# Graph block: down products' last chunks in block order, node statistics in three parts, the last ReLU in VectorE's add, the gate products spread among the tile pairs

## The chip, the cores and the metric

The kernel runs on one core of a Trainium2 chip. A core has five engines with queues of their own: PE (TensorE, matmul), ACT (ScalarE), DVE (VectorE), POOL (GpSimd) and SP (which issues the transfers). Each takes its instructions strictly in the order of the program, and waits at semaphores that the others raise. The metric is the time of one execution on the device, in microseconds.

## What is computed

One block of a graph network over N = 1250 nodes with D = 512 features and 41,250 edges. The part that the change touches, cut from the reference:

```python
for l in range(2):
    agg = jax.ops.segment_sum(x[src], dst, num_segments=n)
    h = x + agg
    h = _prelu(h @ conv_W1[l].T + conv_b1[l], conv_a[l])
    h = h @ conv_W2[l].T + conv_b2[l]
    mean = h.mean(axis=0)                       # over all 1250 nodes
    var = ((h - mean) ** 2).mean(axis=0)
    h = (h - mean) * jax.lax.rsqrt(var + BN_EPS) * bn_gamma[l] + bn_beta[l]
    x = jax.nn.relu(h)
...
x = x0 + gnn(xn) + mix(xn)
y = _layernorm(x)
gh = relu(y @ gfc1_w.T + gfc1_b)
g = (gh @ gfc2_w.T + gfc2_b).mean(over the nodes)
# g mixes eight experts into the two weights of the last feed-forward part
```

The statistics of a feature need its values for all nodes, so nothing after them can begin before the last product of that feature is done; the mean of the gate needs all nodes again.

## The kernel before

The nodes lie in T = 10 tiles of P = 125; two tiles are a chunk (CH = 250 columns, J = HT = 5 chunks, also called pairs). The 512 features lie in KB = 4 blocks of 128 partitions. Weights and activations are split into a high and a low float16 part and every product takes three passes over four blocks (`passes`, L454), so a product of one chunk and one block is 12 matmuls.

In a layer, PE computes `up` (natural tiles, L454), the sum over the edges (`gather`, L612) and `down` (`transposed`: for each chunk j the four blocks m, L454). ACT takes each down product out of its bank into `gnn_t` (`r2` in memory, L973), DVE takes its statistics (bn_stats, L1438 and L1444). After the last chunk the features are closed in two parts (`BN_PARTS`: blocks 0 to 2, then block 3): aggregate (L1447), square root on ACT (`deviations`, L774), four small operations on DVE (L1451 to L1454). In layer 0 ACT then makes the high part of the next input (`high_in1`, L958) and DVE the low part (`low_in1`, L1413 and L1418), for which the first `up1` matmuls on PE wait. In layer 1 ACT scales, shifts and rectifies `gnn_t` (`relu_chunk`, L951), PE flips each tile to natural order (L518), DVE adds it to `x` (L1478) and takes the statistics of the LayerNorm (L1148, L1136), ACT normalizes (L784), PE flips it back (L508), ACT and DVE split it (L790, L1126), and PE computes the gate products (L454) of which ACT sums the rectified values (L1016).

Two rows `rows` of the last LayerNorm are merged from eight experts by two matmuls (L680) over `tvrow`, on PE behind all of `down1`. `tvrow` is loaded by SP, whose order at this place is the same in both kernels:

```python
            sp.wait_ge(w_split, len(WEIGHTS) - 1)
            sp.dma_start(stage[:, :], dram["w_ffn"]).then_inc(got_wm, 16)

            sp.wait_ge(tmp_free, KB + KB * J * L)
            sp.dma_start(tvrow, dram["tv_rows"]).then_inc(got_tvrow, 16)
```

`w_split` reaches that count when POOL has split the gate's weight (L1639, four operations), for which ACT has made the high part (`high_weight("gate")`, L756) behind the outputs of chunk 1 of `down1`. `tmp_free` is raised by POOL ahead of that split. The DMA lines in the profile are L406 and L409.

Of the kernel before, what the change touches and what calls it, by code (L numbers as in the profile page):

```python
# [23 lines left out]
ALU = mybir.AluOpType  # L24
# [5 lines left out]
P = 125  # L30
T = N // P
# [25 lines left out]
TURN = {"xn": 0, "mix": HT, "bn": HT + 1, "x2": HT + 1 + 2 * L, "out": 2 * HT + 1 + 2 * L}  # L57
BN_PARTS = ((0, KB - 1), (KB - 1, KB))
# [87 lines left out]
def gps_block(nc, dram):  # L146

    with ExitStack() as ctx:
# [273 lines left out]
        def _(pe):  # L422
# [46 lines left out]
            def transposed(phase, w, mov, ready=None, chunks=J):  # L469

                with pe.Fori(0, chunks) as j:
                    if ready:
                        ready(j)
                    product_chunk(phase, w, mov, j, bass.ts(j, CH))
# [158 lines left out]
            def layers(general):  # L633

                for layer in range(L):
# [17 lines left out]
                    transposed(f"down{layer}", weight(f"down{layer}"), a_t,  # L653
                               ready=lambda j: pe.wait_ge(tmp_free, KB + 20 * layer + KB * j + KB))
# [21 lines left out]
            pe.wait_ge(got_tvrow, 32)  # L676
            for r in range(2):

                wait_bank(pe, "x", "rows", r, r)
                nc.tensor.matmul(bank("x", r)[0:P, :], ones[0:E, 0:P], tvrow[:, r, :], start=True, stop=True  # L680
                                 ).then_inc(full["x"], 1)
# [58 lines left out]
        def _(act):  # L740
# [207 lines left out]
            def relu_chunk(layer, chunk, lo=0, hi=KB):  # L948

                for m in range(lo, hi):  # L950
                    nc.scalar.activation(gnn_t[:, m, chunk], gnn_t[:, m, chunk], ACT.Relu, bias=bn_shift[:, m:m + 1],  # L951
                                         scale=bn_scale[:, m:m + 1]).then_inc(layer_out, 1)

# [7 lines left out]
            for layer in range(L):  # L961
# [9 lines left out]
                def down_out(j, m):  # L971
                    wait_full(act, "t", f"down{layer}", KB * j + m)
                    nc.scalar.activation(gnn_t[:, m, j * CH:(j + 1) * CH], bank("t", m), ACT.Identity,  # L973
                                         bias=col("b2", KB * layer + m), scale=1 / (S_W * S_H)).then_inc(free["t", "act"], 1)

                for j in range(J - 1):
                    for m in range(KB):
                        down_out(j, m)
                    if layer == 0 and j < 3:
# [7 lines left out]
                turn = TURN["bn"] + 2 * layer  # L987
                for m in range(KB - 1):
                    down_out(J - 1, m)
                deviations(0, KB - 1, turn, rows_=128)  # L990
                down_out(J - 1, KB - 1)
# [787 lines left out]
```

## Time and profile before

| | |
|---|---|
| median of 3 runs | 531.12 us (530.38 to 532.21) |
| the profiled execution | 531.56 us, of which its span on the core 529.8 us |
| PE busy | 478.6 us, 90% of the span |
| DVE, ACT, POOL busy | 323.4, 251.7, 166.1 us |

The span is the time between the first and last instruction on the core; 1.8 us of the execution lie around it. PE is the busiest engine, so what matters is where it stands idle or runs at the lower of its two clocks, and which work it does that others hide.

### The profile page before, as it was taken

The numbers are of one execution on the slowest core, as the hardware profiler recorded it, in microseconds if no ns is written. First come the engines' busy times: TensorE is split into PE (matmuls) and PEld (weight loads), VectorE is DVE, ScalarE is ACT, GpSimd is POOL, SyncE is SP. The second block draws the span as 40 slices with busy tenths as digits, with TensorE's granted clock in tenths as the row PEclk, the third lists the DMA queues.
The fourth block names the chain that finished last, engine by engine and source line by source line (L and its number), as shares of the span: only waits on it lengthen the run. The fifth ranks groups of instructions, "written<-read, shape, count | busy, mean of one in ns | idle before, by whom it ended". The sixth has DMA issues, their size and how long they took to land.

```text
span 529.8 us, 10016 instructions
## 1 busy us (share of the span) xinstructions
PE 478.6 (90%) x3589; PEld 363.3 (69%) x3589; DVE 323.4 (61%) x737; ACT 251.7 (48%) x526; POOL 166.1 (31%) x176
## 2 busy tenths in 40 slices
PE   2989999997997997997999995999999978989893
PEld 1767558875764665664899993668999857866641
DVE  4667698746969855863453536644333376439777
ACT  4778334137451345153235553534336377743344
POOL 1469154003039103033124990002321323303502
PEclk9989999999999989998899997999999957999998
DMA  8602001200102002002100001000000295000015
GB/s 245 188 2 79 1 12 70 81 1 29 51 2 80 2 1 79 2 6 84 74 0 0 2 1 58 1 0 1 0 0 1 83 396 240 1 0 1 1 41 153
DMA packets 5245, 27.42 MB, mean 52 GB/s; under 512 B 1036, under 2 KB 1161, under 8 KB 3544
## 3 DMA queue, kind: packets, MB, share of 16 engines
q1 hardware_dynamic: 5208, 26.92, 14.7%
q8 instruction: 24, 0.39, 0.3%
q14 instruction: 13, 0.11, 0.1%
HBM read 24.36 MB, written 2.56 MB: 51 GB/s over the span
## 4 chain that ended last, share of the span: by engine, by line
PE 73%; DVE 13%; ACT 9%; issue 3%; POOL 1%; DMA 1%; SPq 0%; ACTq 0%; DVEq 0%
PE ps L454 45%; PE ps L612 17%; PE ps L443 5%; PE ps L704 2%; PE ps L508 2%; DVE r L1126 1%; PE ps L440 1%; ACT wslot L756 1%; DVE r L1578 1%; PE ps L518 1%; DVE stat L1148 1%; DVE r L1590 1%; POOL late L1631 1%; DVE r L1568 1%; ACT late L864 1%
## 5 line engine op out<-in xcount | busy, mean ns | idle before, releaser
L454 PE MATMUL ps<-r,wslot 128*128 128x250 f16 x840 | 97.7, 277 | 4.4 <-DVE r L1126 4.3
L454 PEld LDWEIGHTS ps<-r,wslot 128*128 128x128 f16 x840 | 83.1, 100 | 16.9 <-DVE r L1126 5.9
L612 PE MATMUL ps<-late,r 125*128 (+1 forms) x800 | 89.7, 274 | 3.8 <-issue 3.8
L612 PEld LDWEIGHTS ps<-late,r 125*128 125x128 f16 x800 | 78.8, 99 | 15.0 <-issue 4.5
L1639 POOL TENSOR_TENSOR wslot<-stage,wslot 128x512 f16<-128x512 f32 x32 | 39.4, 1261 | 155.7 <-ACT wslot L756 155.7
L454 PE MATMUL ps<-wslot,r 128*125 128x512 f16 x300 | 69.4, 382 | 0.0
L454 PE MATMUL ps<-wslot,late 128*125 128x512 f16 x240 | 56.3, 389 | 6.3 <-DVE late L1418 5.9
L1667 POOL TENSOR_TENSOR late<-ohs,late 128x250 f16<-128x250 f32 x40 | 25.6, 651 | 99.2 <-ACT late L929 99.2
L454 PEld LDWEIGHTS ps<-wslot,r 128*125 128x125 f16 (+1 forms) x300 | 39.4, 137 | 22.2 <-issue 2.3
L454 PE MATMUL ps<-late,wslot 128*128 x480 | 51.5, 270 | 0.0
L454 PEld LDWEIGHTS ps<-wslot,late 128*125 128x125 f16 x240 | 32.8, 140 | 25.2 <-issue 7.5
L767 ACT ACTIVATE late<-ps 125x500 f16<-125x500 f32 x25 | 14.7, 587 | 74.0 <-PE ps L443 74.0
L454 PEld LDWEIGHTS ps<-late,wslot 128*128 128x128 f16 x480 | 46.7, 97 | 4.5
L1399 DVE TENSOR_SCALAR ohs<-ohs,cols 128x250 f32<-128x250 f32 x40 | 16.1, 405 | 48.3 <-ACT ohs L924 48.3
L924 ACT ACTIVATE ohs<-ps,bias_a 128x250 f32<-128x250 f32 x40 | 18.5, 466 | 37.1 <-PE ps L612 29.9
L1127 DVE SCALAR_TENSOR_TENSOR r<-ps,r 125x512 f16<-125x512 f32 (+1 forms) x30 | 20.4, 684 | 22.7 <-ACT r L780 14.9
L780 ACT ACTIVATE r<-ps 125x512 f16<-125x512 f32 x20 | 12.0, 599 | 39.1 <-PE ps L454 39.1
L1107 DVE TENSOR_TENSOR ohs<-iota,sources 125x2048 f16<-125x2048 f16 x25 | 30.4, 1218 | 0.1
L1438 DVE BATCH_NORM_STATS2 stat<-r x32 | 13.3, 421 | 26.4 <-ACT r L973 26.4
L443 PE MATMUL ps<-ohs 125*128 125x80 f16 x400 | 28.4, 205 | 0.9 <-DVE ohs L1117 0.8
L443 PEld LDWEIGHTS ps<-ohs 125*128 125x128 f16 x400 | 21.9, 99 | 10.0 <-issue 6.7
L973 ACT ACTIVATE r<-ps,cols 128x250 f32<-128x250 f32 x40 | 18.3, 465 | 19.4 <-PE ps L454 19.4
(181 smaller groups left out, 745.3 us busy)
## 6 DMA issues: line engine op xcount, KB each, us to landing
late<-in_tv SPq DMA_DIRECT2D x2, 4096.0 KB, 17.5
x<-in_x SPq DMA_DIRECT2D x5, 448.0 KB
out<-r SPq DMA_DIRECT2D x10, 224.0 KB
stage<-in_w_up SPq DMA_DIRECT2D x2, 1024.0 KB, 5.8
stage<-in_w_down SPq DMA_DIRECT2D x2, 1024.0 KB, 4.7
stage<-in_w_lin SPq DMA_DIRECT2D x1, 1024.0 KB, 6.5
stage<-in_w_k SPq DMA_DIRECT2D x1, 1024.0 KB, 4.8
stage<-in_w_q SPq DMA_DIRECT2D x1, 1024.0 KB, 4.9
```

Source lines behind the costliest of these rows:

```text
L443: mm_ = nc.tensor.matmul(ps[:, 6 + slot, bass.ds(at[c], SPAN)], oh_s[:, slot, c, :], oh_d[:, slot, c, :], start=False, stop=(c == WC - 1))
L454: last = nc.tensor.matmul(out, stat_(hs, b), mov(hm, b), start=start and n == 0, stop=stop and n == 3 * blocks - 1)
L612: last = nc.tensor.matmul(bank("t", m), u_nat[layer][:, p, h, m * 128:(m + 1) * 128], counts(h)[:, chunk], start=(start and h == 0 and p = ...
L767: nc.scalar.activation(adj[:, :, w * WIN:(w + 1) * WIN], ps[0:P, 6 + w % 2, 0:WK].rearrange("p (d h) -> p h d", h=T), ACT.Copy, accum_out= ...
L924: nc.scalar.activation(act_tmp[:, m, :], bank("t", m), ACT.Identity, bias=bias_a[:, KB * layer + m:KB * layer + m + 1], scale=S_H / S_X).t ...
L973: nc.scalar.activation(gnn_t[:, m, j * CH:(j + 1) * CH], bank("t", m), ACT.Identity, bias=col("b2", KB * layer + m), scale=1 / (S_W * S_H) ...
L1107: nc.vector.tensor_tensor(oh_s[:, slot].rearrange("p c (s r) -> p c s r", r=RUN), iota_s.unsqueeze(1).to_broadcast([P, WC, 128 // RUN, RUN ...
L1127: return nc.vector.scalar_tensor_tensor(out, src, scale, hi, ALU.mult, ALU.subtract)
L1399: nc.vector.tensor_scalar(negative[:, q, :], act_tmp[:, q, :], 0.0, col("conv_a", layer), ALU.min, ALU.mult).then_inc(neg_ready, 1)
L1438: ins = nc.vector.bn_stats(bn_stat[:, m, bass.ts(j, 6)], gnn_t[:, m, bass.ts(j, CH)])
L1639: last = nc.gpsimd.tensor_tensor(wslot[:, i % SLOTS, 1, k, :], stage[:, k * D:(k + 1) * D], wslot[:, i % SLOTS, 0, k, :], ALU.subtract)
L1667: nc.gpsimd.tensor_tensor(a_t[:, 1, m, chunk], act_tmp[:, m, :], a_t[:, 0, m, chunk], ALU.subtract).then_inc(tmp_free, 1)
```

## The change

**Down products.** Chunks 0 to 2 stay in the loop over chunks. The last two chunks are taken block by block: (block 0, chunk 3), (block 0, chunk 4), (block 1, chunk 3) and so on (`DOWN`, eight products behind number `ENDS` = 12). In layer 1 the two matmuls over `tvrow` stand on PE between product 11 and product 12, with their wait for the load.

**Node statistics.** `BN_PARTS` has three parts: blocks 0 and 1, block 2, block 3. DVE puts the statistics of the next part and the first chunk of the last part among them. ACT takes five outputs of the tail ahead of the first square root.

**ReLU.** `relu_chunk` on ACT is gone. In layer 1 DVE scales and shifts `gnn_t` (`scaled_chunk`), and its add to `x` takes the maximum with zero on the way. The merge of `rows` on DVE moves ahead of the tail of `down1` (`ln_rows`).

**Gate.** The gate products of pair g now follow as soon as pair g is split, with the flips of pairs g + 1 and g + 3 among them.

```diff
-TURN = {"xn": 0, "mix": HT, "bn": HT + 1, "x2": HT + 1 + 2 * L, "out": 2 * HT + 1 + 2 * L}
-BN_PARTS = ((0, KB - 1), (KB - 1, KB))
+TURN = {"xn": 0, "mix": HT, "bn": HT + 1, "x2": HT + 1 + 3 * L, "out": 2 * HT + 1 + 3 * L}
+BN_PARTS = ((0, 2), (2, 3), (3, 4))
+BY_CHUNK = J - 2
+DOWN = [(_m, _j) for _j in range(BY_CHUNK) for _m in range(KB)] + [(_m, _j) for _m in range(KB) for _j in range(BY_CHUNK, J)]
+ENDS = KB * BY_CHUNK
...
+            def down(layer):
+                w = weight(f"down{layer}")
+                with pe.Fori(0, BY_CHUNK) as j:
+                    pe.wait_ge(tmp_free, KB + KB * J * layer + KB * j + KB)
+                    product_chunk(f"down{layer}", w, a_t, j, bass.ts(j, CH))
+                if layer:
+                    pe.wait_ge(got_tvrow, 32)
+                    for r in range(2):
+                        wait_bank(pe, "x", "rows", r, r)
+                        nc.tensor.matmul(bank("x", r)[0:P, :], ones[0:E, 0:P], tvrow[:, r, :], start=True, stop=True
+                                         ).then_inc(full["x"], 1)
+                for i, (m, j) in enumerate(DOWN):
+                    if i >= ENDS:
+                        pe.wait_ge(tmp_free, KB + KB * J * layer + KB * j + KB)
+                        product(f"down{layer}", i, i % KB, w, m, a_t, slice(j * CH, (j + 1) * CH))
...
             wait_weight(pe, "gate")
-            for g in range(HT + 2):
-                for t in (2 * g, 2 * g + 1):
-                    if g < HT:
-                        flip_tile_to_nat("y", "gnn", gnn_t, t, lambda m: pe.wait_ge(layer_out, KB * g + m + 1))
-                for t in (2 * g - 2, 2 * g - 1):
-                    if 1 <= g <= HT:
-                        pe.wait_ge(ln_done, T + T + t + 1)
-                        flip_tile_to_t("x", "x2", x2_nat, t)
-                if g >= 2:
-                    wait_done(pe, "x", "x2", 2 * g - 2)
-                    product_chunk("gate", weight("gate"), x2_t, g - 2, slice((g - 2) * CH, (g - 1) * CH))
+            flip_gnn(0)
+            flip_gnn(1)
+            flip_x2(0)
+            flip_gnn(2)
+            for g in range(HT):
+                wait_done(pe, "x", "x2", 2 * g + 2)
+                for m in range(KB):
+                    product("gate", KB * g + m, m, weight("gate"), m, x2_t, slice(g * CH, (g + 1) * CH))
+                    if m == 1 and g + 1 < HT:
+                        flip_x2(g + 1)
+                if g + 3 < HT:
+                    flip_gnn(g + 3)
...
+                down_out(ENDS, ENDS + 5)
+                deviations(0, 2, turn, rows_=128)
+                down_out(ENDS + 5, ENDS + 6)
+                if layer == 0:
+                    act.wait_ge(norm_ready, turn + 1)
+                    high_in1(0, 0, 2)
+                deviations(2, 3, turn + 1, rows_=128)
+                down_out(ENDS + 6, ENDS + 8)
...
+            normalize_x2(0)
+            high_x2(0)
+            for g in range(HT):
                 if g + 1 < HT:
-                    relu_chunk(L - 1, slice((g + 1) * CH, (g + 2) * CH))
...
+                    normalize_x2(g + 1)
+                gate_out(g, 0, 2)
+                if g + 1 < HT:
+                    high_x2(g + 1)
+                gate_out(g, 2, KB)
...
+                if layer:
+                    ln_rows()
...
+                spread(0)
+                scales(0)
+                spread(1)
+                first_chunk(0)
+                scales(1)
+                spread(2)
+                first_chunk(1)
+                scales(2)
+                first_chunk(2)
...
+            scaled_chunk(1)
             dve.wait_ge(mixed, T)
...
+                    nc.vector.scalar_tensor_tensor(x[:, t, :], bank("y", t % 2)[0:P, :], 0.0, x[:, t, :], ALU.max, ALU.add
+                                                   ).then_inc(free["y", "dve"], 1)
...
+            add_gnn(0)
+            normalizer_of(0)
+            for g in range(HT):
+                if g + 1 < HT:
+                    add_gnn(g + 1)
+                if g + 3 < HT:
+                    scaled_chunk(g + 3)
+                for t in (2 * g, 2 * g + 1):
+                    low_tile_t("x2", x2_t, t)
+                if g + 1 < HT:
+                    normalizer_of(g + 1)
```

Two places in the order of instructions, as the two programs issue them. Line numbers differ between the kernels: before, L454 is a matmul of a product, L680 the matmuls over `tvrow` (which lies in `ohs`), L518 and L508 the flips; in the changed kernel these are L459, L485, L534 and L524. PE before, from the end of `down1` to the first gate products:

```order
L454 MATMUL ps<-late,wslot 128x250 x12
L471 REGISTER_ALU
L471 COMPARE_AND_BRANCH
L673 UNCONDITIONAL_BRANCH
L680 MATMUL ps<-ohs,ones 125x512 x2
L518 MATMUL ps<-ident,r 125x128 x16
L508 MATMUL ps<-ident,r 128x125 x8
L518 MATMUL ps<-ident,r 125x128 x8
L508 MATMUL ps<-ident,r 128x125 x8
L454 MATMUL ps<-r,wslot 128x250 x48
```

PE in the changed kernel, from the last product of the loop over chunks:

```order
L459 MATMUL ps<-late,wslot 128x250 x12
L477 REGISTER_ALU
L477 COMPARE_AND_BRANCH
L485 MATMUL ps<-ohs,ones 125x512 x2
L459 MATMUL ps<-late,wslot 128x250 x96
L688 UNCONDITIONAL_BRANCH
L534 MATMUL ps<-ident,r 125x128 x16
L524 MATMUL ps<-ident,r 128x125 x8
L534 MATMUL ps<-ident,r 125x128 x8
L459 MATMUL ps<-r,wslot 128x250 x24
L524 MATMUL ps<-ident,r 128x125 x8
L459 MATMUL ps<-r,wslot 128x250 x24
```

The matmuls over `tvrow` have moved ahead of eight products (96 matmuls), and one set of eight flips stands no longer ahead of the first gate product. DVE before, from the last small operation of the node statistics (L1468 and L1471 merge `rows`):

```order
L1454 TENSOR_TENSOR bn_shift<-cols,bn_shift 128x1
L1468 TENSOR_SCALAR rows<-rows 125x1024
L1471 SCALAR_TENSOR_TENSOR rows<-ps,rows 125x512 x2
L1478 TENSOR_TENSOR x<-ps,x 125x512 x2
L1148 BN_STATS stat<-x 125x6 x2
L1136 BN_AGGR mv<-stat 125x2 x2
L1142 RECIPROCAL rstd<-std 125x2
L1143 SCALAR_TENSOR_TENSOR shift<-mv,rstd 125x2
```

DVE in the changed kernel, from the same operation (L1444 is `scaled_chunk`, L1531 the add with the maximum, L1535 its statistics, L1145 the split):

```order
L1499 TENSOR_TENSOR bn_shift<-cols,bn_shift 128x1
L1444 TENSOR_SCALAR r<-r,bn_scale,bn_shift 128x250 x5
L1531 SCALAR_TENSOR_TENSOR x<-ps,x 125x512 x2
L1535 BN_STATS stat<-x 125x6 x2
L1155 BN_AGGR mv<-stat 125x2 x2
L1444 TENSOR_SCALAR r<-r,bn_scale,bn_shift 128x250 x4
L1161 RECIPROCAL rstd<-std 125x2
L1162 SCALAR_TENSOR_TENSOR shift<-mv,rstd 125x2
L1531 SCALAR_TENSOR_TENSOR x<-ps,x 125x512 x2
L1535 BN_STATS stat<-x 125x6 x2
L1444 TENSOR_SCALAR r<-r,bn_scale,bn_shift 128x250 x4
L1145 TENSOR_TENSOR r<-ps,r 128x4x125 x2
```

The merge of `rows` has left this place, and the scaling of `gnn_t`, which was ACT's, has come in.

## Rows read from the trace of the kernel before

**Rows 1.** Chain that ended last, in order of time: start us, us, engine, tile, line.

```profile
295.09 24.34 PE ps L454 x228
326.57 4.52 PE ps L454 x12
...
397.71 24.34 PE ps L454 x228
...
439.40 1.93 PE ps L508 x8
441.33 5.87 PE ps L454 x48
...
472.38 0.57 ACT ps L1016 x2
```

**Rows 2.** Waits, 320.6 to 333.9 us: us in total, times, longest us.

```profile
PE ps L454 <- DVE late L1418: 5.9, 1, 5.9
```

**Rows 3.** Timeline behind `down0`: start us, us, engine, line, operation.

```profile
324.73 1.37 DVE L1413 TENSOR_SCALAR ohs<-r,bn_scale,bn_shift 128x250 f32<-128x250 f32 x4
...
326.01 1.40 DVE L1418 SCALAR_TENSOR_TENSOR late<-ohs,late 128x250 f16<-128x250 f32 x4
...
326.57 7.10 PE L454 MATMUL ps<-wslot,late 128*125 128x512 f16 x24 [5.88 <-DVE late L1418]
```

**Rows 4.** Timeline of ACT, POOL and SP during `down1`.

```profile
408.36 1.90 ACT L756 ACTIVATE wslot<-stage 128x2048 f16<-128x2048 f32 x1
...
410.33 4.50 POOL L1639 TENSOR_TENSOR wslot<-stage,wslot 128x512 f16<-128x512 f32 x4 [9.60 <-ACT wslot L756]
...
414.87 0.35 SPq L406 DMA_DIRECT2D stage<-in_w_ffn  x1
415.26 0.32 SPq L409 DMA_DIRECT2D ohs<-in_tv_rows  x1
```

**Rows 5.** DMA issues: KB each, us from issue to landing.

```profile
late<-in_tv SPq DMA_DIRECT2D x2, 4096.0 KB, 17.5
stage<-in_w_ffn SPq DMA_DIRECT2D x1, 1024.0 KB, 5.1
```

**Rows 6.** Packets that started in 414.8 to 419.0, then in 419.0 to 421.0 us.

```profile
DMA packets 129, 1.05 MB, mean 250 GB/s; under 512 B 1, under 2 KB 1, under 8 KB 1
DMA packets 31, 0.05 MB, mean 25 GB/s; under 512 B 23, under 2 KB 23, under 8 KB 31
```

**Rows 7.** Timeline at the end of `down1`.

```profile
422.07 0.47 ACT L973 ACTIVATE r<-ps,cols 128x250 f32<-128x250 f32 x1 [0.81 <-PE ps L454]
422.57 0.42 DVE L1444 BATCH_NORM_STATS2 stat<-r 128x6 f32<-128x250 f32 x1 [0.86 <-ACT r L973]
423.03 0.59 DVE L1447 BATCH_NORM_AGGREGATE mv<-stat 128x2 f32<-128x30 f32 x3
...
423.24 1.98 PE L680 MATMUL ps<-ohs,ones 8*125 8x512 f32 x4
...
424.79 1.57 ACT L951 ACTIVATE r<-r,bn_shift,bn_scale 128x250 f32<-128x250 f32 x3 [0.48 <-DVE bn_shift L1454]
```

**Rows 8.** Windows: PE, PEld, DVE, ACT, POOL busy, PE's clock (1.00 is 2.4 GHz), DMA.

```profile
321.00:334.00 13.00, 7.24 (x25) 4.13 (x26) 7.99 (x27) 5.82 (x13) 0.00 (x0) 0.74 0.14 56
...
423.00:441.00 18.00, 12.86 (x47) 9.42 (x46) 14.16 (x38) 12.30 (x26) 4.73 (x6) 0.57 0.96 396
```

**Rows 9.** Groups of the gate stage, 444 to 475 us: busy us, mean ns.

```profile
L784 ACT ACTIVATE r<-x,shift,rstd 125x512 f32<-125x512 f32 x6 | 4.6, 806 | 3.4 <-DVE shift L1143 3.4
...
L1126 DVE TENSOR_TENSOR r<-ps,r 128x500 f16<-128x500 f32 x6 | 3.8, 676 | 5.5 <-ACT r L790 5.5
...
L518 PE MATMUL ps<-ident,r 128*125 128x128 f32 x16 | 2.1, 273 | 0.0
...
L1478 DVE TENSOR_TENSOR x<-ps,x 125x512 f32<-125x512 f32 x4 | 2.6, 686 | 5.0 <-PE ps L518 5.0
L1148 DVE BATCH_NORM_STATS2 stat<-x 125x6 f32<-125x512 f32 x4 | 2.6, 685 | 0.1
```

More of the change, by code:

```diff
@@ L652, in layers @@
                     wait_weight(pe, f"down{layer}")
-                    transposed(f"down{layer}", weight(f"down{layer}"), a_t,
-                               ready=lambda j: pe.wait_ge(tmp_free, KB + 20 * layer + KB * j + KB))
+                    down(layer)
             pe.wait_ge(rare_ready, 1)
@@ L674, in _, with flip_gnn, flip_x2 @@
                 layers(False)
[L676 to L681, printed above, removed]
[L682 to L693 removed]
+            def flip_gnn(g):
+                for t in (2 * g, 2 * g + 1):
+                    flip_tile_to_nat("y", "gnn", gnn_t, t, lambda m: pe.wait_ge(layer_out, KB * g + m + 1))
+            def flip_x2(g):
+                for t in (2 * g, 2 * g + 1):
+                    pe.wait_ge(ln_done, T + T + t + 1)
+                    flip_tile_to_t("x", "x2", x2_nat, t)
+            wait_weight(pe, "gate")
+            flip_gnn(0)
[10 more added lines that the diff above has]
+                    flip_gnn(g + 3)
             pe.wait_ge(g_ready, 1)
@@ L946, in hidden @@
                 last.then_inc(free["t", "act"], 1)
[L948 to L952, printed above, removed]
             def high_in1(j, lo=0, hi=KB):
@@ L969, in _, with down_out @@
                             normalize(mix_nat, mix_nat, t)
[L971 to L979, printed above, removed]
+                def down_out(lo, hi):
+                    for i in range(lo, hi):
+                        m, j = DOWN[i]
+                        wait_full(act, "t", f"down{layer}", i)
+                        nc.scalar.activation(gnn_t[:, m, j * CH:(j + 1) * CH], bank("t", i % KB), ACT.Identity,
+                                             bias=col("b2", KB * layer + m), scale=1 / (S_W * S_H)).then_inc(free["t", "act"], 1)
+                for j in range(BY_CHUNK):
+                    down_out(KB * j, KB * j + KB)
+                    if layer == 0:
                         for t in (2 * j + 4, 2 * j + 5):
@@ L1414, in low_in1 @@
                                             ALU.mult, ALU.add).then_inc(bn_out, 1)
-                for m in range(KB):
+                for m in range(lo, hi):
                     dve.wait_ge(bn_out, KB * j + m + 1)
@@ L1419, in low_in1, with scaled_chunk, ln_rows @@
                                                    ALU.max, ALU.subtract).then_inc(in_low, 1)
+            def scaled_chunk(g, lo=0, hi=KB):
+                chunk = slice(g * CH, (g + 1) * CH)
+                for m in range(lo, hi):
+                    nc.vector.tensor_scalar(gnn_t[:, m, chunk], gnn_t[:, m, chunk], bn_scale[:, m:m + 1], bn_shift[:, m:m + 1],
+                                            ALU.mult, ALU.add).then_inc(layer_out, 1)
+            def ln_rows():
+                dve.wait_ge(got_ln, 32)
+                then(nc.vector.tensor_scalar(rows[:, 0:2, :], rows[:, 0:2, :], 1 - LN_MERGE * E, None, ALU.mult))
+                for r in range(2):
+                    wait_full(dve, "x", "rows", r)
+                    nc.vector.scalar_tensor_tensor(rows[:, r, :], bank("x", r)[0:P, :], LN_MERGE, rows[:, r, :], ALU.mult, ALU.add
+                                                   ).then_inc(free["x", "dve"], 1)
             for layer in range(L):
@@ L1464, in _ @@
                         low_up(1, t)
-            dve.wait_ge(got_ln, 32)
-            then(nc.vector.tensor_scalar(rows[:, 0:2, :], rows[:, 0:2, :], 1 - LN_MERGE * E, None, ALU.mult))
-            for r in range(2):
-                wait_full(dve, "x", "rows", r)
-                nc.vector.scalar_tensor_tensor(rows[:, r, :], bank("x", r)[0:P, :], LN_MERGE, rows[:, r, :], ALU.mult, ALU.add
-                                               ).then_inc(free["x", "dve"], 1)
-            dve.wait_ge(mixed, T)
@@ L1474, in _ @@
-            for g in range(HT + 1):
-                if g < HT:
-                    for t in (2 * g, 2 * g + 1):
-                        wait_full(dve, "y", "gnn", t)
-                        nc.vector.tensor_tensor(x[:, t, :], bank("y", t % 2)[0:P, :], x[:, t, :], ALU.add
-                                                ).then_inc(free["y", "dve"], 1)
-                    wait_done(dve, "y", "gnn", 2 * g + 2)
-                    pair_statistics(x, g)
-                if g:
-                    for t in (2 * g - 2, 2 * g - 1):
-                        low_tile_t("x2", x2_t, t)
-                if g < HT:
-                    normalizer(2 * g, 2 * g + 2, TURN["x2"] + g)
+            scaled_chunk(1)
```

101 lines of the change are left out of this document (53 added, 48 removed).

## The prediction

> **What bounds the kernel now.** I read the page's busy times first: PE works 90% of the span, so the time is lost where PE stands or runs slowly. The chain of work that ended last shows where. Behind `down0` the chain leaves PE at 319.4 (its 228 matmuls are 19 products, 24.34 us, so 1.281 us each; the twentieth ends at 320.7) and comes back at 326.57; behind `down1` it leaves at 422.05 (the twentieth product ends at 423.3, where the next matmuls on PE start at 423.24, which I take as the end) and the gate products start at 441.33 [rows 1, 7]. So there are two gaps: 5.9 us at `down0`, put down to DVE's low part of the next input [rows 2], and 18 us at `down1`, in which PE only does flips. In both stretches the clock fell: over 321 to 334 it was 0.74 in the mean, over 423 to 441 0.57, so a good part at 1.2 GHz in place of 2.4 [rows 8]. The gate products end at 472.38 [rows 1], 49.1 us behind the end of `down1`. What the change is worth is read from three distances: end of `down0` to the third tile of `up1`, start of `down1` to its end, end of `down1` to the end of the gate.
>
> **Layer 0: from the end of down0 to up1.** Before, the 24 matmuls of the first two tiles of `up1` run 326.57 to 333.67 [rows 3], the first tile in 4.52 [rows 1] because the clock was at its lower level. The third tile follows. In the new order the products of blocks 0 and 1 end 5.1 us (four products) ahead of the last. The price of closing a part is read at `down1`: the product ends at 421.95, ACT's output is there at 422.54, statistics at 422.99, aggregates from 423.03, and the scale is ready at 424.79 [rows 7]. That is 2.8 us for three blocks, 2.6 for two, 2.4 for one (0.2 for an aggregate). Counted in the time of before, with `down0` ending at 320.7: the first part's square root waits for a fifth output of ACT (a product ends at 316.85, its output 317.44), scales at 318.6. ACT's high parts (1.57 us for 3, 0.52 each [rows 7]) and DVE's (1.37 and 1.40 us for 4, 0.35 each [rows 3]) have blocks 0 and 1 ready at 320.8 and 321.2, as PE comes free. The third part cannot start before DVE has closed the second, at 322.0; two statistics of 0.42, an aggregate, the first chunk of block 2 until 323.8, four small operations of 0.2, then 0.5 on ACT and 0.4 on DVE: block 3 is ready at 325.6. The first tile of `up1` ends at 326.3 at full clock, 326.9 at half; the second at 329 to 331. The third needs the bank of the first, which ACT and DVE give back behind the low parts of chunk 1, at about 329.6. I take 330.2 where it was 333.7 plus 0.2: a gain of **3.7 us**, between 2.0 (all of it at half clock) and 4.4 (none).
>
> **Layer 1: a wait in the middle of down1.** This is the term that decides. Before, PE came to the matmuls over `tvrow` at 423.24, and they cost nothing: DVE's statistics were running beside them [rows 7]. Now they stand behind product 11, which ends eight products (10.25 us) ahead of 423.24: at **413.0**. SP cannot issue the load of `tvrow` by then. It stands in SP's order behind the 1 MB load into `stage`, and that waits for POOL's split of the gate's weight. POOL's four operations run from 410.33 to 414.83, released by ACT's high part, which ran 408.36 to 410.26 behind the outputs of chunk 1; SP issues the two loads at 414.87 and 415.26 [rows 4]. Nothing in the change touches this chain, and it hangs on the first eight products of `down1`, which stay as they were. The packets of `tvrow` also run last: of 160 packets from 414.8 on, 129 started before 419.0 and hold 1.05 MB, and the 31 behind them hold 0.05 MB [rows 6], the 48 KB of `tvrow`. The big load lands 5.1 us after its issue, at 420.0 [rows 5]; the small one with it or a little later, 420.0 to 420.7. I take 420.5. PE stands from 413.0 to 420.5: **7.5 us** (7.0 to 7.8). Behind PE's wait stand the two matmuls and all eight tail products, and for these wait ACT's outputs and DVE's statistics; nothing else is left to do meanwhile.
>
> The page "DMA: Bandwidth & Descriptors" of the Trainium skill (Anatomy of one DMA) gives a transfer a fixed cost of about 2 us beside its bytes, by which a load of 48 KB alone would land some 2.1 us after 415.26 and the wait would be 4.4 us in place of 7.5 and the sum some +2, by an estimate from that page. Its section Queues, rings and completion order has descriptors of one ring consumed in order on each engine; by that the small load comes behind the big one, and the trace's packets agree.
>
> The matmuls over `tvrow` are now on the path: **2.0 us** [rows 7]. **Clock:** PE has stood over 7 us. Where it stood before, the first 12 matmuls of `up1` took 4.52 us and all 24 took 7.10 [rows 1, 3], so the second 12 took 2.58: 1.9 lost in the restart. I take **1.7 us** here, between 0 and 2.6. So `down1` ends at 423.24 + 7.5 + 2.0 + 1.7, in the time of before 434.4, later by 11.2.
>
> **Layer 1: from the end of down1 to the end of the gate.** Call the end of `down1` zero. Part 1 (blocks 0, 1) has its scale at -2.1, part 2 at 0.5, part 3 at 2.7, by the same prices; the last block of chunk 0 is scaled at 3.1 (0.35 us each on DVE by the same shape in rows 3). Then DVE scales chunk 1 (1.4), until 4.5, and adds the first pair (2 of 0.69), takes its statistics (2 of 0.69) [rows 9], aggregates, scales chunk 2 (1.4, which hides the square root) and has the normalizer at 9.1. Before, ACT began to normalize some 9.6 behind the end of `down1`: little is won here, since what the parts and the moved merge save (2 us of DVE) is spent on DVE's scaling (20 operations, 7 us in all, in place of 10 us on ACT). ACT normalizes two tiles (0.81 each [rows 9]), PE flips them until about 12. DVE in the meantime adds pair 1, takes its statistics and scales chunk 3 until 13.1; then come the low parts of pair 0 (2 of 0.68): the first gate product starts at **14.5**. Before, it was 441.33 less 423.24: 18.1. From there PE has 20 products (25.6), four sets of x2 flips and two of gnn flips, 8 matmuls each at 1.03 (before: 1.93 at half clock [rows 1]; the 16 of rows 9 took 2.1), together 6.2, and no wait: in each pair DVE has about 5.9 us (four operations of 0.69, four of 0.35, two of 0.68, small ones 0.4) against PE's 7.2. With 0.6 for the lower clock at the start the gate ends at 14.5 + 25.6 + 6.2 + 0.6 = 46.9, against 49.1: a gain of **2.2 us** (0.5 to 4.0; the clock and DVE's queue behind pair 1 make the bounds).
>
> **At no cost.** The maximum in the add is in the same pass: DVE's form with two operations takes 0.35 us over 250 columns, as the form with one source does [rows 3], so 0.7 over 512, and the add alone takes 0.69 [rows 9]. The 8 MB of expert weights start when `down1` ends, now 11 us later, and need at least 17.5 [rows 5]; the gate still covers them by over 20 us. The stages after the gate are not touched.
>
> **Sum**, against the profiled execution of 531.56: -3.7 + 7.5 + 2.0 + 1.7 - 2.2 = +5.3, so 536.9. That execution is 0.4 above the median of the three runs, 531.12, so the forecast is **536.4 us**. All bounds together give +0.2 to +9.9; as they are independent, 2.8 to 7.8 holds most of this case: 533.9 to 538.9.
>
> **Rivals.**
> - *The loads come in time (faster).* If `tvrow` were there at 413.0, the sum would be -3.7 + 2.0 - 2.2 = -3.9: 527.2. That needs an issue before about 408; the point between faster and slower is a wait of 3.9 us, its clock included, in place of 9.2. Against it: SP's issue at 415.26 and the split that it waits for [rows 4]. What speaks for it is only that the trace is one execution. 0.06.
> - *The small load overtakes the big one.* The big one takes 5.1 us [rows 5], of which 4.2 are its 1.05 MB at 250 GB/s [rows 6], so a small one that runs at once could land 0.9 behind its issue, at 416.2: the wait is 4.3 shorter, the clock's loss about 0.7 less, the sum +0.3, 531.4. The packets speak against it [rows 6]. 0.04.
> - *The early statistics pay the wait back.* The upper ends of both gains (4.4 and 4.0) with no clock lost: +1.1, 532.2. For it: both stretches had a low clock, and PE is denser now. 0.07.
> - *DVE becomes the bound of the gate.* It has 1.3 us of room in a pair; POOL works beside it. If its operations there take a quarter longer, each of five pairs ends on DVE: -2.2 turns to about +0.5, in all +8.0, 539.1. 0.12.
> - The case of the forecast: 0.71.
>
> A measurement of this kernel can tell about 0.3%, 1.6 us: faster is below 529.5, slower above 532.7. Faster 0.07, the same 0.10, slower 0.83. The range from 532.3 to 539.0 leaves out the first rival and the outer part of the others.
>
> **What would show it.** In the profile after: PE idle for some 7 us between the third chunk of `down1` and the matmuls over `tvrow`, put down to the load or to nothing, with SP's issue of `tvrow` 2 us behind the start of that gap; `down1` from first to last matmul 37 us in place of 25.7; the gap behind `down0` split in three with the third `up1` tile 9.5 us behind the end of `down0` (before 13); the first gate product 14 to 15 us behind the end of `down1`. The prediction is wrong if the gap in `down1` is under 4 us, or if the gate starts less than 12 us behind `down1`.

## The result, and the profile after

The changed kernel takes 538.67 us in the median of four runs (536.49 to 540.88), the kernel before 531.26 beside it: ratio 1.0129, with a 95% interval from 1.0077 to 1.0182. It is slower. Its profiled execution took 538.08 us with a span of 536.3 us; 6.5 us more than that of before. Among the experiments below, single runs lay over 1.5% above the fastest of their kernel (one each of the first three, and two of the kernel with POOL's adds moved back and DVE scaling, among them its profiled one of 532.12 us): the medians hold them, the ratios leave them out.

I went by the distances that the prediction named. All times below are from the two profiled executions.

| stretch | before | after | change | forecast |
|---|---|---|---|---|
| start of the program to the end of `down0` | 320.69 | 322.12 | +1.4 | 0 |
| end of `down0` to the third tile of `up1` | 13.2 | 8.6 | -4.5 | -3.7 |
| from there to the start of `down1` | 63.7 | 63.7 | 0 | 0 |
| `down1`, first to last matmul | 25.7 | 39.3 | +13.6 | +11.2 |
| end of `down1` to the end of the gate | 49.1 | 45.3 | -3.8 | -2.2 |
| the rest | 57.5 | 57.3 | -0.2 | 0 |

The first line I take as no part of the change but as scatter from one execution to the next: in the traces of the kernels below, which do the same work up to there, `down0` ended anywhere between 317.6 and 324.5. Without it the change costs 5.1 us in this pair.

The chain of work that ended last, of the kernel after (start us, us, what), around the end of `down1`:

```profile
394.60 10.26 PE ps L459 x96
405.25 1.91 ACT wslot L776
407.22 4.50 POOL wslot L1709 x4
412.14 5.15 DMA ohs<-in_tv_rows
417.33 3.77 PE ps L485 x4
421.10 12.64 PE ps L459 x96
436.15 0.90 DVE r L1444 x3
```

This answers to [rows 1]. Before, the chain ran through `down1` on PE alone. Now it leaves PE, goes through the split of the gate's weight on ACT and POOL and the load of `tvrow`, and comes back at 417.33. The timeline of the kernel after shows the place (start us, us, engine and line, instruction, and in brackets the idle time before it and who ended it):

```profile
411.74 0.35 SPq L411 DMA_DIRECT2D stage<-in_w_ffn  x1
412.14 0.32 SPq L414 DMA_DIRECT2D ohs<-in_tv_rows  x1
417.33 3.77 PE L485 MATMUL ps<-ohs,ones 8*125 8x512 f32 x4 [7.37 <-DMA ohs<-in_tv_rows]
421.04 12.69 PE L459 MATMUL ps<-late,wslot 128*128 128x250 f16 x96
```

SP issued the load 2.2 us after PE had come to the wait (409.96), and 17.7 us behind the first matmul of `down1`, as in the kernel before (415.26 less 397.55); PE stood 7.37 us. The two matmuls over `tvrow` then took 3.77 us where they took 1.98 before, and the 96 matmuls of the tail 12.69 where eight products at full speed take 10.25. The windows of the kernel after name the reason (columns: stretch, its length, busy time of PE, PEld, DVE, ACT, POOL with counts, PE's granted clock, DMA share, GB/s):

```profile
410.00:417.33 7.33, 0.00 (x0) 0.00 (x0) 1.62 (x2) 0.47 (x1) 1.72 (x2) 0.64 0.44 150
417.33:421.00 3.67, 3.67 (x4) 1.15 (x4) 0.69 (x1) 0.00 (x0) 0.00 (x0) 0.50 0.00 0
421.00:424.00 3.00, 3.00 (x16) 2.15 (x16) 0.69 (x1) 0.25 (x1) 0.00 (x0) 0.50 0.00 0
424.00:427.00 3.00, 3.00 (x22) 2.40 (x21) 0.83 (x2) 0.69 (x2) 0.00 (x0) 0.71 0.00 0
427.00:430.00 3.00, 3.00 (x31) 2.73 (x29) 1.25 (x5) 1.01 (x3) 0.00 (x0) 1.00 0.00 0
```

The clock fell while PE stood, was at 0.50 (1.2 GHz) up to 424 and back at 1.00 by 427, some 8 us after PE had started again: 1.8 us lost in the two matmuls and 2.4 in the tail, 4.2 together.

The gains are there too. Behind `down0`, PE's timeline of the kernel after, which answers to [rows 3], has one gap of 5.9 us split into three short ones:

```profile
322.73 1.48 PE L459 MATMUL ps<-wslot,late 128*125 128x512 f16 x6 [0.61 <-DVE late L1437]
325.31 0.86 PE L459 MATMUL ps<-wslot,late 128*125 128x512 f16 x3 [1.10 <-DVE late L1437]
327.11 3.45 PE L459 MATMUL ps<-wslot,late 128*125 128x512 f16 x15 [0.94 <-DVE late L1437]
330.75 2.80 PE L459 MATMUL ps<-wslot,late 128*125 128x512 f16 x12 [0.19 <-DVE r L1146]
```

PE stood there 2.8 us in all, and the clock stayed up, as the window of the same stretch as in [rows 8] shows (columns as above): 1.00, before 0.74.

```profile
321.00:334.00 13.00, 10.15 (x53) 6.00 (x51) 11.43 (x38) 7.71 (x17) 0.00 (x0) 1.00 0.17 60
```

Behind `down1` the first gate product starts 14.3 us after its end, before 17.9 by the same view (18.1 by the chain, which the prediction used):

```profile
444.60 2.17 DVE L1444 TENSOR_SCALAR r<-r,bn_scale,bn_shift 128x250 f32<-128x250 f32 x4
443.16 2.50 POOL L1763 TENSOR_TENSOR x<-x,rows 125x512 f32<-125x512 f32 x2 [8.71 <-ACT r L804]
448.00 2.73 PE L459 MATMUL ps<-r,wslot 128*128 128x250 f16 x24 [1.47 <-DVE r L1145]
```

The matmul row is PE's first two gate products; the two rows ahead of it, DVE's scaling of a chunk beside POOL's add, come up again below.

### The profile page after: what moved, and what is told of

Same layout as the page of the kernel before. It is cut to its first block, busy times and chain, and to the rows that moved or that the text cites. A ratio compares the mean times of both kernels' runs of the same rounds, so it can differ in the third digit from the quotient of the medians.

```text
span 536.3 us, 9962 instructions
## 1 busy us (share of the span) xinstructions
PE 480.8 (90%) x3589; PEld 363.1 (68%) x3589; DVE 333.4 (62%) x765; ACT 243.2 (45%) x508; POOL 166.2 (31%) x176
## 3 DMA queue, kind: packets, MB, share of 16 engines
HBM read 24.36 MB, written 2.56 MB: 50 GB/s over the span
## 4 chain that ended last, share of the span: by engine, by line
PE 74%; DVE 12%; ACT 7%; issue 3%; POOL 2%; DMA 2%; SPq 0%; ACTq 0%; DVEq 0%
PE ps L459 45%; PE ps L628 16%; PE ps L448 5%; PE ps L724 2%; PE ps L524 2%; ACT wslot L776 1%; PE ps L445 1%; PE ps L534 1%; DVE r L1145 1%; DVE r L1648 1%; DMA ohs<-in_tv_rows 1%; DVE r L1660 1%; DVE r L1444 1%; POOL late L1701 1%; POOL wslot L1709 1%
## 5 line engine op out<-in xcount | busy, mean ns | idle before, releaser
L459 PE MATMUL ps<-r,wslot 128*128 128x250 f16 x840 | 97.6, 276 | 5.8 <-DVE r L1145 5.7
L459 PEld LDWEIGHTS ps<-r,wslot 128*128 128x128 f16 x840 | 82.7, 100 | 18.2 <-DVE r L1145 7.5
L628 PE MATMUL ps<-late,r 125*128 (+1 forms) x800 | 88.4, 272 | 3.4 <-issue 3.3
L459 PE MATMUL ps<-wslot,r 128*125 128x512 f16 x300 | 74.0, 400 | 0.0
L459 PEld LDWEIGHTS ps<-wslot,r 128*125 128x125 f16 (+1 forms) x300 | 41.3, 143 | 24.7 <-issue 6.3
L459 PE MATMUL ps<-wslot,late 128*125 128x512 f16 x240 | 54.9, 380 | 3.1 <-DVE late L1437 2.7
L459 PE MATMUL ps<-late,wslot 128*128 (+1 forms) x480 | 54.0, 276 | 0.0
L459 PEld LDWEIGHTS ps<-late,wslot 128*128 128x128 f16 x480 | 47.7, 100 | 7.2 <-issue 1.5
L787 ACT ACTIVATE late<-ps 125x500 f16<-125x500 f32 x25 | 14.7, 587 | 74.0 <-PE ps L448 74.0
L459 PEld LDWEIGHTS ps<-wslot,late 128*125 128x125 f16 x240 | 31.8, 136 | 21.7 <-DVE late L1437 3.0
L459 PE MATMUL ps<-late,r 128*125 128x512 f16 x120 | 27.4, 380 | 0.0
```

The costliest lines, as they stand in the source:

```text
L459: last = nc.tensor.matmul(out, stat_(hs, b), mov(hm, b), start=start and n == 0, stop=stop and n == 3 * blocks - 1)
L628: last = nc.tensor.matmul(bank("t", m), u_nat[layer][:, p, h, m * 128:(m + 1) * 128], counts(h)[:, chunk], start=(start and h == 0 and p = ...
L787: nc.scalar.activation(adj[:, :, w * WIN:(w + 1) * WIN], ps[0:P, 6 + w % 2, 0:WK].rearrange("p (d h) -> p h d", h=T), ACT.Copy, accum_out= ...
```

## Experiments

Each kernel ran six or twelve times, beside the kernel before (medians 531.8 to 532.7 us). Ratios are to it.

**The wait: does it make the loss, and what makes the wait?** Four kernels. In the first, SP loads `tvrow` ahead of its wait for the split of the gate's weight:

```diff
+            sp.wait_ge(tmp_free, KB + KB * J * L)
+            sp.dma_start(tvrow, dram["tv_rows"]).then_inc(got_tvrow, 16)
             sp.wait_ge(w_split, len(WEIGHTS) - 1)
             sp.dma_start(stage[:, :], dram["w_ffn"]).then_inc(got_wm, 16)
-            sp.wait_ge(tmp_free, KB + KB * J * L)
-            sp.dma_start(tvrow, dram["tv_rows"]).then_inc(got_tvrow, 16)
```

> The changed kernel with SP's load of tvrow ahead of its wait for the gate's split. My theory (PE stands in down1 only because the load stands behind that wait and behind the 1 MB load): the wait of 7.4 us and the 4.2 us of lower clock behind it go, the 2.0 us of the two matmuls stay on the path; down1 takes 27.7 us from first to last matmul in place of 39.3, and the time is 527 us, 0.8% below the kernel before. Rival (the stall has another cause, such as the bank or the code behind the loop): down1 stays at 39 us and the time at 538.

Measured: 527.03 us, ratio 0.9903 (0.9870 to 0.9937), where the changed kernel has 1.0129. PE comes to the matmuls without a stop and they take what they took before:

```profile
407.07 1.98 PE L485 MATMUL ps<-ohs,ones 8*125 8x512 f32 x4
408.98 10.41 PE L459 MATMUL ps<-late,wslot 128*128 128x250 f16 x96
```

`down1` takes 27.8 us, the gate still starts 14.3 behind its end. So one line of SP's order turns the change from slower into faster, and the wait with its clock is worth 12 us by the ratios.

The second only swaps the two loads, which still wait for the split as in the changed kernel:

```diff
             sp.wait_ge(w_split, len(WEIGHTS) - 1)
-            sp.dma_start(stage[:, :], dram["w_ffn"]).then_inc(got_wm, 16)
-
             sp.wait_ge(tmp_free, KB + KB * J * L)
             sp.dma_start(tvrow, dram["tv_rows"]).then_inc(got_tvrow, 16)
+            sp.dma_start(stage[:, :], dram["w_ffn"]).then_inc(got_wm, 16)
```

> The changed kernel with the two loads swapped at the same moment, tvrow ahead of the 1 MB. Theory of a queue in order: the small load lands some 2 us behind its issue in place of 5.2, PE's wait is 4.2 us in place of 7.4, with less clock lost, and the time is about 534. Rival (the load's own latency makes the 5.2 us, whoever is ahead): the wait stays over 7 us and the time at 538.

Measured: 535.12 us, ratio 1.0042 (1.0016 to 1.0069). The rows of its chain and its timeline:

```profile
411.84 2.17 DMA ohs<-in_tv_rows
414.05 3.77 PE L484 MATMUL ps<-ohs,ones 8*125 8x512 f32 x4 [3.99 <-DMA ohs<-in_tv_rows]
417.75 12.63 PE L458 MATMUL ps<-late,wslot 128*128 128x250 f16 x96
```

Ahead of the 1 MB load the 48 KB land in 2.17 us, behind it in 5.15: the small load waited for the big one. The wait falls from 7.37 to 3.99, and yet the matmuls behind it take the same 3.77 us and the tail 12.63: in these two traces the clock cost as much after 4 us as after 7.4, and the "less clock lost" of the expectation did not come. The page "DMA: Bandwidth & Descriptors" of the Trainium skill (Anatomy of one DMA — SWDGE (gpsimd) path) has about 2 us of fixed cost for a transfer, fitted there for transfers that GpSimd issues. SP issues this one, and its 2.17 us agree.

The third puts the matmuls, and DVE's merge of them, behind `down1` again, all else as changed:

```diff
                     pe.wait_ge(tmp_free, KB + KB * J * layer + KB * j + KB)
                     product_chunk(f"down{layer}", w, a_t, j, bass.ts(j, CH))
+                for i, (m, j) in enumerate(DOWN):
+                    if i >= ENDS:
...
                 if layer:
                     pe.wait_ge(got_tvrow, 32)
...
-                if layer:
-                    ln_rows()
-
...
             scaled_chunk(1)
+            ln_rows()
```

> The changed kernel with the two matmuls over tvrow and DVE's merge of rows behind down1 again, as in the kernel before; SP as it was. Theory: down1 takes 25.7 us, all 13.6 us of it come back, and DVE's 2 us of merge move into the stretch behind down1: 525 to 527.5. Rival (the early start of the tail's statistics, and not the position of the matmuls, costs the time): over 535.

Measured: 527.76 us, ratio 0.9902 (0.9874 to 0.9931), a quarter of a us over the expected range. `down1` takes 25.7 us; the first gate product starts 16.3 us behind its end, 2 us later than in the changed kernel, for the matmuls and DVE's merge stand there now. The place in the middle wins nothing, even when the load is early: the same ratio as the first kernel.

The fourth is the kernel before, with only the two matmuls moved between the third and fourth chunk (`transposed` gets a first chunk, and the four lines stand between two calls of it).

> The kernel before with only the two matmuls over tvrow and their wait moved to between chunk 2 and chunk 3 of down1. Theory: this alone costs the 13.6 us that the changed kernel shows in down1: 543 to 546, down1 at 39 us. Rival (the block order of the tail has a part in it): under 540.

Measured: 546.79 us, ratio 1.0276 (1.0235 to 1.0318), 0.8 us above the expected range. The timeline, then a window:

```profile
418.35 3.77 PE L659 MATMUL ps<-ohs,ones 8*125 8x512 f32 x4 [7.50 <-DMA ohs<-in_tv_rows]
422.05 11.69 PE L454 MATMUL ps<-late,wslot 128*128 x96
```

```profile
424.00:425.00 1.00, 1.00 (x8) 0.76 (x7) 0.00 (x0) 0.23 (x1) 0.00 (x0) 0.64 0.00 0
```

The move by itself makes the loss, in a kernel that has nothing else of the change: 14.7 us by the ratio. Its trace shows 12.7 us more in `down1` (38.4 in place of 25.7), 1.0 more from there to the end of the gate, and 1.6 more in the eight matmuls after the gate (5.26, before 3.67). In `down1` it is 0.9 less than the changed kernel's +13.6, at the same wait: here the clock was back some 6.4 us after PE had started again, in the changed kernel 8.4, so it lost 3.2 us of clock and not 4.2. Why it differs between two traces with the same work behind the wait is open.

**The clock.** The one term that was off by more than half was the clock behind the wait. This kernel waits at the same place, but runs four tail products ahead of the two matmuls:

```diff
                 if layer:
                     pe.wait_ge(got_tvrow, 32)
-                    for r in range(2):
...
                 for i, (m, j) in enumerate(DOWN):
                     if i >= ENDS:
...
+                    if layer and i == ENDS + 3:
+                        for r in range(2):
```

> The changed kernel, in which PE still stands in the middle of down1 until the load of tvrow is there, but then runs the first four tail products and only then the two matmuls over tvrow. The wait stays at about 7.4 us. It tells apart what brought the clock back so late after the wait (4.2 us lost in place of the 1.7 forecast). Theory A, the two matmuls over 8 rows in fp32, which stand first behind the wait, do not count as work for the clock: with 48 full matmuls first, the clock comes back some 4 us after the restart, the loss is about 2 us, down1 takes 37 us in place of 39.3 and the median is about 2 us under the changed kernel, ratio to before about 1.009. Theory B, the loss follows from the standing alone, whatever comes behind it: down1 stays at 39 us and the ratio at 1.013.

Measured: 536.58 us, ratio 1.0100 (1.0061 to 1.0138). The median is 2 us under the changed kernel's, though the intervals overlap; the trace is plainer (timeline, then windows with columns as above):

```profile
414.76 6.78 PE L459 MATMUL ps<-late,wslot 128*128 128x250 f16 x48 [7.46 <-DMA ohs<-in_tv_rows]
421.46 1.98 PE L489 MATMUL ps<-ohs,ones 8*125 8x512 f32 x4
423.37 5.29 PE L459 MATMUL ps<-late,wslot 128*128 128x250 f16 x48
```

```profile
414.76:418.00 3.24, 3.24 (x17) 2.37 (x18) 0.00 (x0) 0.47 (x1) 0.00 (x0) 0.53 0.00 0
418.00:421.46 3.46, 3.46 (x34) 2.97 (x31) 0.00 (x0) 0.94 (x2) 0.00 (x0) 1.00 0.00 0
```

With 48 full matmuls first, the clock is back 3.2 us after the start, in place of some 8. They lose 1.6 us (6.7 from start to start against 5.12), and nothing of `down1` behind them is slow. `down1` takes 36.9 us in place of 39.3. So far the traces stand at 4.2, 4.1 and 3.2 us of clock with the two matmuls over `tvrow` first, and 1.6 with products first; the restart behind `down0` in the kernel before, products first as well, lost 1.9. That speaks for theory A, on one trace of one kernel. What in the two matmuls makes it was not taken apart.

**The two gains.** The first kernel is that of before with layer 0's part of the change alone (order of `down0`'s last chunks, statistics in three parts); the second is the first experiment's kernel with the gate's old order on PE, ACT and DVE. The cores of their diffs:

```diff
+PARTS0 = ((0, 2), (2, 3), (3, 4))
...
+                    for i, (m, j) in enumerate(DOWN):
+                        if layer == 0 and i >= ENDS:
```

> The kernel before with the block order of the tail and the three parts in layer 0 alone; layer 1 and the gate as before. Theory: the 4.5 us between the end of down0 and the third tile of up1 are all of what layer 0 gives: 527 us, 0.991 of the kernel before. Rival (the denser stretch has a price elsewhere, or the gain was one execution's clock): over 530.

```diff
-            for g in range(HT):
...
-                    if m == 1 and g + 1 < HT:
-                        flip_x2(g + 1)
...
+            for g in range(HT + 2):
+                if g < HT:
+                    flip_gnn(g)
...
+                if g >= 2:
+                    wait_done(pe, "x", "x2", 2 * g - 2)
+                    product_chunk("gate", weight("gate"), x2_t, g - 2, slice((g - 2) * CH, (g - 1) * CH))
```

> The version with the early load, its gate products in the old order (pair g behind the flips of pair g + 2), ReLU and scaling on DVE as changed. Theory: the early start of the gate products makes the 3.8 us that the stretch from the end of down1 to the end of the gate gained, so it is 3 to 4 us above the version with the early load: 530 to 531. Rival (the gain is that ReLU left ACT and the merge of rows left DVE): within 1.5 us of it, 527 to 528.5.

Measured: layer 0 alone 529.92 us, ratio 0.9941 (0.9911 to 0.9972). The expected 527 us and 0.991 were missed, and the median lies at the rival's edge of 530: by the ratio layer 0 gives 3.1 us (1.5 to 4.7). In its trace the whole 4.5 is there, for the third tile of `up1` starts 8.7 us behind the end of `down0` (324.45), as in the changed kernel, and no stretch behind it pays more than 0.4 back:

```profile
333.11 2.80 PE L458 MATMUL ps<-wslot,late 128*125 128x512 f16 x12 [0.19 <-DVE r L1150]
```

What makes the difference between the 4.5 and the 3.1 is open; the interval holds both.

The old gate order: 531.60 us, ratio 0.9972 (0.9947 to 0.9998), 3.7 us above the early load by the ratios, as expected. Its gate ends 49.1 us behind `down1` (423.5), as before:

```profile
462.16 10.40 PE L459 MATMUL ps<-r,wslot 128*128 128x250 f16 x96
```

The new order ends it at 45.3 to 47.4 in the traces of the changed kernel, the early load, the swap and the kernel with four products first. So the interleaving makes the gain behind `down1`. What this kernel keeps of the change there (the three parts of layer 1's statistics, ReLU and scaling on DVE) wins nothing in sum without it; its pieces were not tried one by one.

**A better kernel.** These take the early load, leave the two matmuls behind `down1`, and take DVE's merge away: ACT copies the two banks out, scaled, and POOL adds them to `rows`. The first has that alone. In the second, ACT scales chunks 1, 3 and 4 of `gnn_t` as well.

```diff
+            def take_rows():
+                for r in range(2):
+                    wait_full(act, "x", "rows", r)
+                    nc.scalar.activation(merged_rows[:, r, :], bank("x", r)[0:P, :], ACT.Copy, scale=LN_MERGE
...
             wait_done(pool, "x", "rows", 2)
+            pool.wait_ge(rows_scaled, 1)
+            for r in (1, 0):
+                nc.gpsimd.tensor_tensor(rows[:, r, :], rows[:, r, :], merged_rows[:, r, :], ALU.add).then_inc(rows_ready, 1)
```

> The version with the early load, the two matmuls over tvrow behind down1's tail, their banks taken by ACT into a buffer and added to rows by POOL (DVE keeps only the first scaling). Theory: the matmuls cost PE 2.0 us in the middle of down1 and nothing behind it, where PE waits, and ACT is idle there too: 2 us under the early load's 527, 525. Rival (DVE or PE is held up by the banks): no gain, 527.

> As rows_act, and chunks 1, 3 and 4 of gnn_t are scaled by ACT in place of DVE. Theory (DVE, 95% busy between the end of down1 and the first gate product, sets that stretch): 3.4 us of scaling leave its way, the first gate product comes some 3 us earlier, 522. Rival (ACT's queue becomes the wait): no better than rows_act.

Measured: 525.67 us, ratio 0.9878 (0.9838 to 0.9919), and 526.79 us, ratio 0.9881 (0.9840 to 0.9923). The first is as expected, though its gain over the early load alone (0.9903) is not clear of the noise; the second missed its 522. Its first gate product did come 2.7 us earlier (13.5 us behind `down1` against 16.2), but its gate ended only 0.5 earlier, and the eight matmuls after the gate took 5.37 us where the first kernel had 3.67. In both, DVE's scaling is slow beside POOL's adds (in the second 2.64 us for four operations). The timeline of the first:

```profile
419.34 3.58 DVE L1453 TENSOR_SCALAR r<-r,bn_scale,bn_shift 128x250 f32<-128x250 f32 x5
419.57 2.56 POOL L1769 TENSOR_TENSOR rows<-rows,wslot 125x512 f32<-125x512 f32 x2 [1.94 <-ACT wslot L1049]
```

Two more kernels put POOL's adds behind its wait for ACT's first normalized tile, some 7 us later:

```diff
             for t in range(T):
                 pool.wait_ge(ln_done, 2 * T + t + 1)
+                if t == 0:
+                    pool.wait_ge(rows_scaled, 1)
+                    for r in (1, 0):
+                        nc.gpsimd.tensor_tensor(rows[:, r, :], rows[:, r, :], merged_rows[:, r, :], ALU.add).then_inc(rows_ready, 1)
```

> As rows_act, but POOL adds the two rows to their tensor behind ACT's first normalized tile, some 8 us later, so that POOL does nothing while DVE scales chunk 1. Theory: DVE's scaling is slowed by POOL's work on fp32 rows beside it (3.58 us for five in rows_act where five alone would take 1.7). Then the five take about 1.7 us, the first gate product starts 14.4 us behind the end of down1 in place of 16.2, and the median is 1 to 2 us under rows_act, ratio to before about 0.985. Rival: the slow scaling has another cause (ACT's or PE's use of the same tensor beside it): it stays at 3.6 us and the ratio at 0.988.

> As act_share (ACT scales chunks 1, 3 and 4), with POOL's two adds some 8 us later as in rows_late. Theory: the scaling of chunk 2 on DVE takes 1.4 us in place of 2.64 and the first gate product starts 12.3 us behind the end of down1 in place of 13.5; the gate has four more units of work on ACT, so the end of the gate moves by less: ratio 0.985 to 0.988. Rival: what is won ahead of the first gate product is given back behind the gate, as in act_share (a stall of 5.4 us where rows_act had 3.7): ratio 0.988, no better than act_share.

Measured: with DVE scaling, 527.54 us, ratio 0.9882 (0.9836 to 0.9927), no gain. The timeline is that of a run of 532.12 us, the longest of its six, so what it says beyond DVE's and POOL's rows counts for little:

```profile
423.63 1.69 DVE L1453 TENSOR_SCALAR r<-r,bn_scale,bn_shift 128x250 f32<-128x250 f32 x5
430.88 1.29 DVE L1541 BATCH_NORM_STATS2 stat<-x 125x6 f32<-125x512 f32 x2
432.08 4.13 DVE L1453 TENSOR_SCALAR r<-r,bn_scale,bn_shift 128x250 f32<-128x250 f32 x4
430.63 2.50 POOL L1772 TENSOR_TENSOR rows<-rows,wslot 125x512 f32<-125x512 f32 x2 [8.71 <-issue]
433.21 2.54 POOL L1774 TENSOR_TENSOR x<-x,rows 125x512 f32<-125x512 f32 x2
```

The five operations took 1.69 us as the theory said, and the next four, which now stand beside POOL's adds, took 4.13: the stall moved along. In this trace the first gate product still starts 16.3 us behind `down1`. The expectation had named the cause rightly and missed where the cost would go.

With ACT scaling: 522.33 us, ratio 0.9835 (0.9801 to 0.9870), just under the expected range and the fastest kernel of this study. Here DVE has only chunk 2 to scale, which now falls ahead of POOL's adds:

```profile
422.41 1.34 DVE L1465 TENSOR_SCALAR r<-r,bn_scale,bn_shift 128x250 f32<-128x250 f32 x4
425.01 2.50 POOL L1781 TENSOR_TENSOR rows<-rows,wslot 125x512 f32<-125x512 f32 x2 [8.06 <-issue]
428.23 2.95 PE L461 MATMUL ps<-r,wslot 128*128 128x250 f16 x24
463.31 3.67 PE L727 MATMUL ps<-late,ohs 128*128 128x512 f32 x8 [0.47 <-ACT ohs L1078]
```

The first gate product starts 12.1 us behind `down1` (416.15), and the gate ends 44.7 behind. The eight matmuls after the gate took 3.67 us, where the kernel with the early adds had 5.37. That isn't the adds' doing, since the first of these kernels, with its adds early, had 3.67 too. The clock was 1.00 over the eight here and 0.63 over the first 3 us of them in the kernel with the early adds; why it had fallen there is open. The intervals of the ratios with early and late adds overlap by 0.3%, so what the later adds bring to ACT's variant, 2.4 us by the ratios, is not certain.

## Why the prediction was right, and where it was off

536.4 us was forecast with a range from 532.3 to 539.0, slower with 0.83; 538.67 was measured. Step by step:

- **The wait in `down1`: right.** 7.5 us forecast, 7.37 in the changed kernel, 7.50 with the move alone. PE was expected ahead of SP's issue by 2.3 us (413.0 and 415.26); it was 2.2. That nothing in the change touches the chain from ACT's high part over POOL's split to SP is what the chain of the kernel after shows. The experiment with the early load showed that this wait decides the sign.
- **The two matmuls on the path: right** (2.0; 1.9 without the wait, as the early load shows).
- **The clock: mis-sized.** The step "I take 1.7 us here, between 0 and 2.6" measured 4.2, outside its own bounds. I took the restart from the stretch behind `down0`, where products stand first; here the first work behind the wait is the two matmuls over 8 rows. Four products put first brought the loss to 1.6, close to what I had taken. With the move alone, the two matmuls first as well, it was 3.2, so the size is not settled to better than 1 us.
- **Layer 0: right in kind, small in size.** 3.7 forecast, with 4.4 the bound for no low clock; measured 4.5 in the trace and 3.1 by the ratio of layer 0 alone. Block 3 came 5.0 us behind the end of `down0`, as reckoned (4.9); what came out shorter lies behind it, where the clock stayed at 1.00 through gaps of 0.6, 1.1 and 0.9 us, and I had allowed for some of the lower clock.
- **The gate: right place, small in size.** First gate product forecast 14.5 behind `down1`, measured 14.3. The end came at 45.3, not 46.9: the clock was 1.00 from the first gate product on (24 matmuls in 2.73 us), where I had left 0.6 for it, and PE had no wait between the pairs, as forecast. The rest is the flips: I took 1.03 us for a set of eight, its busy time, whose end overlaps the next group; from start to start a set takes 0.86 or 0.87, six sets 5.2 us and not 6.2. The kernel with the early load started its gate at the low clock (24 in 4.93 us) and ended it at 47.4, so part of the 3.8 is the chance of one execution.
- **What the forecast missed, and luck covered:** DVE's scaling was counted at 1.4 us for a chunk everywhere; beside POOL chunk 3 took 2.17 in the changed kernel, on the way to the first gate product. That start still came out right because the steps ahead were counted too long: the normalizer was ready at 8.5 and not 9.1, and the scaling then ended at 13.1, as forecast. The rival "DVE becomes the bound of the gate" had POOL's work beside it in mind, but PE's later pairs never waited for DVE. Its price was also reckoned too high: a quarter more on 5.9 us is 1.5 against 1.3 of room, 1 us in five pairs and not 2.7.
- **The other rivals.** The loads in time (527.2) is what the early load then measured (527.03). That the small load overtakes the big one is refuted by the swap: in front it takes 2.17 us, behind 5.15. The lower end of all bounds together is +0.6 by its own terms (-4.4 + 7.0 + 2.0 - 4.0), not +0.2; nothing else rests on it.

The terms as measured, -4.5 + 7.4 + 1.9 + 4.2 - 3.8 = +5.2, make the change's part in the profiled pair; the 1.4 us before `down0` make the rest of its 6.5. The medians, 7.4 apart, lie a little further; their interval (4.1 to 9.7) holds both.

## What to carry to other kernels

When work moves ahead on the busiest engine, look first at when its inputs were issued, not only at when they were used: a load that was free behind the stage stood behind another engine's wait in SP's order, and one line of that order was worth 12 us here, more than all the gains of the change. A stall on PE costs its length and the restart, and in these traces the restart cost least (1.6 us against 3.2 to 4.2) when matmuls over all 128 rows stood first behind the wait, and not the two over 8 rows. Before work is given to DVE, look at what POOL does in those microseconds; moving POOL's work away only helps if DVE's next scaling isn't there already.

## What the runs showed of the hardware

- **A stop of 4.0 us on PE cost as much clock as one of 7.4 us** (3.77 us for the two matmuls and 12.63 or 12.69 for the tail after either), and behind either the clock came back late. With 48 matmuls of 250 columns over 128 rows first it came back after 3.2 us. With the two matmuls over `tvrow` first (512 columns over 8 rows, f32) it came back some 8 us after PE's start in two traces and 6.4 in a third. Stops of 0.6, 1.1 and 0.9 us within 5 us cost none (clock 1.00).
- **DVE's f32 scaling stands still while POOL adds f32 tensors.** Five operations take 1.69 us alone and 3.58 beside 2.56 us of POOL; four take 1.34 alone and 4.13 beside POOL's two runs of 2.5. By single operations, one scaling stands beside each add: it takes 1.2 to 1.4 us in place of 0.40 (0.74 where it began late in the add), and in all eight cases of four traces it ends 0.15 us behind the end of the add. In sum three quarters of the overlap are added. DVE's statistics beside the same adds of POOL (1.29 for two) are not slowed. The page "SBUF — State Buffer" of the Trainium skill (SBUF: two separate sides) says that DVE in a two-port mode and GpSimd exclude each other on a shared pair of ports for the length of an instruction. These rows agree with the exclusion; in which mode the scaling ran, no row here shows.
